# A pair-convolution and expert kernel: mask in the projection multiply, resident first-layer weights, fewer fillers before the mix

### What is the reference?

```python
zn = ln(ln_c(x));  zm = z_mask[..., None]            # four gated projections, 128 -> 64
ab_k = sig(zn @ Wg_k + bg_k) * (zn @ W_k + b_k) * zm     # k = 1, 2, 3
pp, lp, ip = the same gated projections of ln(protein_pair), ln(l_pair), ln(inter_pair), without zm
block = einsum('bikc,bkjc->bijc', pp, ab1) + einsum('bikc,bjkc->bijc', ab2, lp) + ab3 * ip
x = x + sig(zn @ Wend + bend) * (ln(block) @ Wsum + bsum) * zm
t = ln(x)                                            # feed-forward: 2 of 8 experts for the whole image
logits = mean(t, tokens) @ Wr + br                   # softmax, capped, softmax, the top 2, softmax
h_e = gelu(t @ W1[e] + b1[e]);  y = sum_e w_e * (h_e @ W2[e] + b2[e])
x = x + ln(y + t) * gamma + beta                     # ln here without affine
```

### What was edited?

Three parts. In the x pass, GpSimd's mask multiply is gone; VectorE makes two scalar_tensor_tensor instructions of 192 columns in place of one tensor_tensor of 384, with the mask as a scalar of the token. In front of the mix, 22 fillers stand in place of 30. At the feed-forward's begin, the first x tiles, the small parameters and all eight experts' W1 are loaded during the mix's last block, group 0 is normed at the mix's end, VectorE reads the picked expert's number and splits W1 out of the resident copy, only W2 is loaded after the pick, the router's chain is reordered and shortened, and the ring of normed groups has 4 places for 2.

```diff
 # projection, GpSimd
-                    if i == 0:
-                        pool.wait_ge(gated, NG_A * n + G + 1)
-                        ...
-                        nc.gpsimd.tensor_tensor(gates, gates, zm, ALU.mult).then_inc(masked, 1)
 # projection, VectorE
-                    if i == 0:
-                        dve.wait_ge(masked, (TPB // 2) * n + g + 1)
-                    else:
-                        dve.wait_ge(gated, NG_A * n + G + 1)
+                    dve.wait_ge(gated, NG_A * n + G + 1)
...
-                        v.tensor_tensor(out, z[:, :, 0:3 * HID]..., gate..., ALU.mult).then_inc(multiplied, 1)
+                        for k in range(size):
+                            zm = s["mask"][:, bass.ds(TPB * n + t0 + k, 1)]
+                            ins = v.scalar_tensor_tensor(out[:, k], z[:, k, 0:3 * HID]..., zm, gate[:, k]..., ALU.mult, ALU.mult)
+                        ins.then_inc(multiplied, 1)
 # mix, SyncE, before the slots of the last block
+                sp.wait_ge(projected, PAIRS * blocks)
+                for k in range(len(CHUNKS)):
+                    sp.wait_ge(stored[0][k], 16)
+                    load_x2(sp, d, s, 0, k)
+                sp.wait_ge(x2_made, PAIRS * blocks)
+                sp.dma_start(s["w1_all"], d["W1e"].rearrange("e c f -> c e f")).then_inc(s["w1_loaded"], 16)
 # mix, TensorE
-            keep_busy(nc, s, psW[:, 1, 0:P], 30)
+            keep_busy(nc, s, psW[:, 1, 0:P], 22)
 # mix, VectorE, at the end
+            dve.wait_ge(coefs2_ready, 2 * NBLK)
+            v.reduce_sum(s["shift_sum"][:], s["coef_2"][:, 1, :], AX.X).then_inc(s["summed_shift"], 1)
+            dve.wait_ge(s["x2_loaded"][0], 16)
+            for i in range(4):
+                norm_x2(nc, s, 0, 0, i)
 # feed-forward, after the pick
-        eng.dma_start(s["w1"][:, k * FF:(k + 1) * FF], d["W1e"][at]...).then_inc(w1_loaded[k], 16)
-        eng.dma_start(w2_raw[:, half_of(k), :], d["W2e"][at]...).then_inc(w2_loaded[k], 16)
+        for k in range(2):
+            sp.dma_start(w2_raw[:, half_of(k), :], d["W2e"][expert(sp, k)]...).then_inc(w2_loaded[k], 16)
 # feed-forward, VectorE
-            route["vector_first"](dve, norm_first)
-            split_low(0)
-            route["vector_biases"](dve)
-            route["split_weights"](dve, 0)
-            route["split_weights"](dve, 1)
+            route["vector_first"](dve, norm, split_low)
+            dve.wait_ge(route["chosen_made"], 1)
+            first = route["expert"](dve, 0)
+            route["vector_picks"](dve)
+            dve.wait_ge(s["w1_loaded"], 16)
+            route["split_weights"](dve, 0, first)
+            route["vector_b1"](dve)
+            route["split_weights"](dve, 1, route["expert"](dve, 1))
+            route["vector_pair"](dve)
             split_low(1)
+            route["vector_weights"](dve)
+            norm_all(2)
             route["vector_last"](dve)
+            norm_all(3)
 # feed-forward, TensorE
-            route["tensor_first"](pe)
             turn(0)
+            route["tensor_logits"](pe)
             turn(1)
-            route["tensor_late"](pe)
+            route["tensor_picks"](pe)
```

More of the change, by code:

```diff
@@ L460, in project_phase @@
         turned, copied, projected = sem("turned"), sem("copied"), sem("projected")
-        gated, masked, multiplied = sem("gated"), sem("masked"), sem("multiplied")
+        gated, multiplied = sem("gated"), sem("multiplied")
         stored = [sem("stored_ab"), sem("stored_pp"), sem("stored_lp")]
@@ L765, in body @@
                         gate = gate[:, 0:size * 3 * HID].rearrange("p (t c) -> p t c", t=size)
-                        v.tensor_tensor(out, z[:, :, 0:3 * HID].rearrange("p t (g c) -> p t g c", c=CC),
-                                        gate.rearrange("p t (g c) -> p t g c", c=CC), ALU.mult).then_inc(multiplied, 1)
+                        for k in range(size):
+                            zm = s["mask"][:, bass.ds(TPB * n + t0 + k, 1)]
+                            ins = v.scalar_tensor_tensor(out[:, k], z[:, k, 0:3 * HID].rearrange("p (g c) -> p g c", c=CC), zm,
+                                                         gate[:, k].rearrange("p (g c) -> p g c", c=CC), ALU.mult, ALU.mult)
+                        ins.then_inc(multiplied, 1)
                     else:
@@ L789, in _ @@
                 stats_of(0, 1, t)
+            dve.wait_ge(mask_made, 1)
             all_blocks(body)
@@ L1094, in slot, with load_parameters, load_into_even @@
                             load_tiles(sp, x_in[:, par], d["x"], n + 2, loaded_x[par][k], (lo, hi))
-            all_pairs(slot)
+            def load_parameters():
+                sp.dma_start(s["wr"][:], d["Wr"]).then_inc(s["route_loaded"], 16)
+                sp.dma_start(s["br"][:], d["br"].rearrange("(o e) -> o e", o=1)).then_inc(s["route_loaded"], 16)
+                sp.dma_start(s["b1_all"][:], d["b1e"]).then_inc(s["biases_loaded"], 16)
+                sp.dma_start(s["b2_all"][:], d["b2e"]).then_inc(s["biases_loaded"], 16)
+                for k in ("gamma", "beta"):
+                    sp.dma_start(s[k][:], d[k].rearrange("(o c) -> o c", o=1).broadcast_to([P, CH])).then_inc(s["affine_loaded"], 16)
+            def load_into_even(blocks):
+                sp.wait_ge(projected, PAIRS * blocks)
[4 more added lines that the diff above has]
+                sp.dma_start(s["w1_all"], d["W1e"].rearrange("e c f -> c e f")).then_inc(s["w1_loaded"], 16)
+            load_parameters()
+            for m in range(NBLK // 2):
+                for par in range(2):
+                    if (m, par) == (NBLK // 2 - 1, 1):
+                        load_into_even(NBLK - 1)
+                    for j in range(PAIRS):
+                        slot(m, par, j)
             for par in range(2):
@@ L1317, in route_parts @@
     E = EXPERTS
-    wr, br = sb("wr", [CH, E]), sb("br", [1, E])
-    shift_sum = sb("shift_sum", [P, 1])
+    wr, br, b1_all, b2_all = s["wr"], s["br"], s["b1_all"], s["b2_all"]
     mean, mean_col = sb("mean_rows", [P, CH]), sb("mean_col", [CH, 1])
[L1321 to L1325, removed]
+    exps, capped, exps_2, rank, index = (sb(k, [1, E]) for k in ("router_exps", "router_capped", "router_exps_2", "router_rank", "expert_index"))
@@ L1326, in route_parts @@
+    top, less_top, total, share, less_top_2, total_2, share_2 = (
+        sb(k, [1, 1]) for k in ("top", "less_top", "total", "share", "less_top_2", "total_2", "share_2"))
+    gap, gap_exp, gap_sum, probe = (sb(k, [1, 1]) for k in ("gap", "gap_exp", "gap_sum", "table_probe"))
+    above, below = sb("router_above", [1, E, 2, E]), sb("router_below", [1, E, E])
+    pick, marked, found = sb("router_picks", [1, 2, E]), sb("router_marked", [1, 2, 2, E]), sb("router_found", [1, 2, 2])
     pick_col, pick_w, b2_weights = sb("pick_col", [E, 2]), sb("pick_w", [E, 2]), sb("b2_weights", [E, P])
-    chosen, w_pair = sb("chosen", [1, 2], I32), sb("w_pair", [1, 2])
@@ L1328, in route_parts @@
-    chosen_f, val = sb("chosen_f", [1, 2]), sb("chosen_val", [1, 2])
-    w_col = sb("w_col", [P, 2])
+    chosen, w_pair, w_col = sb("chosen", [1, 2], I32), sb("w_pair", [1, 2]), sb("w_col", [P, 2])
     w2_raw = sb("w2_raw", [P, NCHUNK, CH])
[L1331 to L1335, removed]
+    loaded, biases_loaded, affine_loaded = s["route_loaded"], s["biases_loaded"], s["affine_loaded"]
@@ L1336, in route_parts @@
+    below_made, own, own_a, probe_made = sem("below_made"), sem("dve_own_r"), sem("act_exp"), sem("probe_made")
+    mean_made, turned, mean_kept, logits = (sem(k) for k in ("mean_made", "mean_turned", "mean_kept", "logits"))
     max_made, probs_ready, gap_made, picks_made, chosen_made = (
         sem(k) for k in ("max_made", "probs_ready", "gap_made", "picks_made", "chosen_made"))
-    w1_loaded, w2_loaded = ([sem(f"{name}_loaded_{k}") for k in range(2)] for name in ("w1", "w2"))
+    w2_loaded = [sem(f"w2_loaded_{k}") for k in range(2)]
@@ L1344, in route_parts @@
+    w1_made, w2_made, b1_made, b2_made = (sem(k) for k in ("w1_made", "w2_made", "b1_made", "b2_made"))
     half_of = lambda k: slice(k * FF // P, (k + 1) * FF // P)
[L1346 to L1351, removed]
@@ L1353, in sync @@
-    def sync(sp):
[L1354 to L1362, removed]
@@ L1364, in scalar, with expert, scalar_table @@
-    def scalar(act):
+    def expert(eng, k):
+        return bass.ds(eng.value_load(chosen[0:1, k:k + 1], min_val=0, max_val=E - 1), 1)
+    def sync(sp):
+        sp.wait_ge(chosen_made, 1)
+        for k in range(2):
+            sp.dma_start(w2_raw[:, half_of(k), :], d["W2e"][expert(sp, k)].rearrange("o (c p) d -> p (o c) d", p=P)
+                         ).then_inc(w2_loaded[k], 16)
+    def scalar_table(act, function):
+        nc.scalar.activation(probe[:], s["ones"][0:1, 0:1], function).then_inc(probe_made, 1)
@@ L1370, in scalar, with scalar_last, gpsimd_first @@
+    def scalar_last(act):
+        act.wait_ge(probs_ready, 2)
```

(97 more changed lines are left out.)

118 lines of the change are left out of this document (41 added, 77 removed).

### What did one profiled run look like?

One profiled execution on the slowest core, in us unless ns is written; L12 is line 12 of the kernel. 1 busy time (PEld: TensorE's weight loads), 2 busy tenths in 40 slices (PEclk: granted clock), 3 DMA queues, 4 the chain that ended last, 5 costly groups with the idle time before them and its releaser, 6 DMA issues. The chain is left out here.

```text
span 1387.2 us, 32119 instructions
## 1 busy us (share of the span) xinstructions
PE 1350.3 (97%) x10164; PEld 1161.8 (84%) x10164; DVE 1173.0 (85%) x3582; ACT 997.1 (72%) x2327; POOL 1007.0 (73%) x1558
## 2 busy tenths in 40 slices
PE   8999999999999999999999999999999999999995
PEld 6877788777887788999977777799999999999994
DVE  7988999888899895777699998777888888888897
ACT  3888888888888888665477776446776677777774
POOL 4999999999999899555399997435555555555574
PEclk9999999999999999999999999999999999999998
DMA  9999999999999999898799994312223222222213
GB/s 224 227 251 261 254 233 261 259 258 234 243 262 246 249 247 271 297 326 312 210 293 335 330 332 172 96 31 62 79 75 92 65 88 77 77 77 77 82 56 91
DMA packets 357527, 267.47 MB, mean 193 GB/s; under 512 B 60432, under 2 KB 332722, under 8 KB 357362
## 3 DMA queue, kind: packets, MB, share of 16 engines
q1 hardware_dynamic: 355800, 264.76, 70.0%
q10 hardware_dynamic: 1290, 0.46, 0.2%
q0 software_dynamic: 272, 0.21, 0.1%
HBM read 171.02 MB, written 94.37 MB: 191 GB/s over the span
## 5 line engine op out<-in xcount | busy, mean ns | idle before, releaser
L1619 ACT ACTIVATE hT<-psH_d,b 128x512 f32<-128x512 f32 x288 | 197.3, 689 | 148.1 <-PE psH_d L1659 148.1
L696 PE MATMUL psZ_a<-w_all,xT_a 128*128 128x128 f32 x1728 | 230.2, 276 | 0.7 <-DVE high_lp L772 0.5
L696 PE MATMUL psZ_a<-w_all,xT_block 128*128 128x384 f32 x576 | 212.7, 492 | 6.8 <-DVE low_ab L766 6.4
L696 PEld LDWEIGHTS psZ_a<-w_all,xT_a 128*128 128x128 f32 x1728 | 209.8, 192 | 4.0 <-ACT xT_a L604 2.4
L620 ACT ACTIVATE sig_a<-psZ_a 128x256 f32<-128x256 f32 (+1 forms) x360 | 153.8, 427 | 81.0 <-PE psZ_a L696 45.8
L632 POOL TENSOR_SCALAR shared<-shared,coefs_early 128x128 f32<-128x128 f32 x468 | 205.0, 458 | 0.0
L1310 DVE TENSOR_SCALAR shared<-shared,coef 128x128 f32<-128x128 f32 x288 | 189.4, 717 | 1.6 <-POOL xh_b L1693 1.6
L683 PE MATMUL psT_a<-ident,shared 128*128 128x128 f32 x1152 | 185.0, 273 | 2.4 <-issue 2.1
L1686 POOL TENSOR_TENSOR u_d<-u_d,gamma 128x512 f32<-128x512 f32 x72 | 93.4, 1298 | 127.0 <-ACT u_d L1602 120.1
L683 PEld LDWEIGHTS psT_a<-ident,shared 128*128 128x128 f32 x1152 | 140.9, 142 | 52.0 <-issue 26.8
L1693 POOL TENSOR_TENSOR xh_b<-shared,b 128x512 f32<-128x512 f32 x72 | 93.5, 1299 | 89.5 <-DVE ffn_sum L1755 88.4
(11 more groups left out here) (238 smaller groups left out, 3170.9 us busy)
## 6 DMA issues: line engine op xcount, KB each, us to landing
shared<-in_x_dram SPq DMA_DIRECT2D x48, 512.0 KB, 6.9
scratch_xT<-xT_block SPq DMA_DIRECT2D x36, 512.0 KB, 5.4
shared<-scratch_xT SPq DMA_DIRECT2D x36, 512.0 KB, 6.2
scratch_x<-x_c SPq DMA_DIRECT2D x36, 512.0 KB, 5.4
shared<-scratch_x SPq DMA_DIRECT2D x36, 512.0 KB, 3.6
shared<-in_x_dram SPq DMA_DIRECT2D x48, 256.0 KB, 5.6
shared<-L_conv_protein_pair_dram SPq DMA_DIRECT2D x24, 512.0 KB, 7.8
shared<-in_L_conv_l_pair_dram SPq DMA_DIRECT2D x24, 512.0 KB, 8.8
```

Of the source, the lines that this page charges most:

```text
L696: ins = nc.tensor.matmul(out, turned_x(G, i, t0, size)[:, j * P:j * P + P], rhs[i], start=True, stop=True)
L1619: nc.scalar.activation(hT[:, S % 2, f, :], psH[:, f, :], ACT.Gelu, bias=s["b1"][:, f:f + 1]).then_inc(gelued, 1)
```

### How fast was the old version?

| | |
|---|---|
| time, median of 3 runs | 1390.44 us (1388.6 to 1393.8) |
| the profiled execution's own time, and its span | 1388.95 us, 1387.2 us |
| granted TensorE clock, mean | 0.994 |
| busy: PE, VectorE (DVE), ScalarE (ACT), GpSimd (POOL) | 1350.3, 1173.0, 997.1, 1007.0 us |
| one block of the projection, start of an x pass to the next | 43.8 us |
| busy in the stretch 75 to 120 us (projection): PE, DVE, POOL | 44.38, 40.94, 42.12 us of 45 |
| mask multiplies on GpSimd (L653), 144 of them | 119.5 us busy, 830 ns each |
| stages: triangle ends, mix ends, first matmul of feed-forward group 0 | about 682, 868.3, 881.2 us |

### Faster or slower?

Faster: a run takes 1.5% less time than it did.

The kernel after takes 1368.5 us (median of four, 1367.4 to 1373.2) against 1390.5 us before (1388.6 to 1393.8): a ratio of 0.9845, 95% interval 0.9829 to 0.9861, so it is faster by 22.0 us in the medians and by 1.55% in the ratio.

A forecast was written before the change was run, and what follows sets the result against it. The prediction took TensorE as nearly full in the projection, VectorE close behind. Savings of 7 (projection), 1.2 (mix's begin) and 5.5 us (feed-forward's begin) sum to 13.7, so 1390.4 us becomes about 1377, between 1363 and 1391.

The forecast's parts named there:

- 7 us from the projection: Projection: moving the mask off GpSimd was expected to save 0.6 us from each of 12 blocks, 7 us.
- about 1 us of room a block: Projection: TensorE's own work was put about 1 us under the 43.8 us that a block takes.
- GpSimd's norms come earlier: Projection: GpSimd was to fall idle by 119.5 us, so its norms would come earlier.
- VectorE's wait, with which the forecast began: Projection: VectorE waited 20.1 us in all for GpSimd's masked gates, part reaching TensorE; the change was to remove this.
- less disturbed: Projection: with GpSimd idle by 119.5 us, the coefficient chain was to be less disturbed; no separate size given.
- VectorE's added work: Projection: two 192-column instructions at 0.70 us against 0.55, 21 us more, about what the waits give back.
- The forecast's strongest way to a slower kernel: X pass: instructions of 0.45 us or more, 12 blocks lose 1.5 us each, about 1402 us; slower by over 0.5%: 0.08.
- The fillers in front of the mix: Before the mix: eight fewer fillers are 1.9 us shorter, GpSimd's norms then set the start, saving 1.2 us.
- The feed-forward's begin: Feed-forward's begin: with W1 resident the first matmul starts some 5 us earlier; 5.5 us taken with the shorter router chain.
- The read of the expert's number: Feed-forward's begin: this read, about 1 us, and a split of about 0.7 us were all to remain before the first matmul.

The follow-up runs named there:

- the 64-byte shift: The kernel after with 64 bytes of unused SBUF in front of the shared buffer, no instruction changed; 1372.5 us, ratio 0.9877 to before.

### Why was the prediction right, and where a step of it missed?

The forecast was 1377 us, between 1363 and 1391; the kernel took 1368.5. The direction held, and the gain was 22.0 us for the 13.7 forecast.

**The main cause.** The projection ends 17.4 us earlier in the profiled execution. Two things do it. The larger is that GpSimd no longer multiplies the gates by the mask. Moved to VectorE alone, the projection became 12.3 us shorter; put back alone into the kernel after, it became 14.7 us longer (549.0 us for 534.3). The usual block takes 43.79 us in both kernels with the mask on GpSimd, and 42.47 in the kernels without a multiply there whose buffers lie on a multiple of 64 bytes; off it the shortest block is still 42.46 to 42.57. The other is that the change moved the large SBUF buffers onto a multiple of 64 bytes. That is worth 2.7 us with the mask on GpSimd (551.7 to 549.0) and 5.1 with it moved alone (539.4 to 534.3, by 32 unused bytes in front of them). The same 32 bytes in the kernel after, which take them off the multiple, cost 11.6 us there and 18.3 us in all. Off the multiple some blocks last longer, by up to 3.1 us; on it none behind the first lasts over 0.3 us longer.

**The step that failed: 7 us from the projection.** The forecast took 0.6 us from each of 12 blocks; the usual block became 1.33 us shorter. It took TensorE as nearly full, with about 1 us of room a block, and VectorE as close behind. It let GpSimd's norms come earlier without a price, and missed that GpSimd's queue was full too: in 470 us of the projection GpSimd was busy for 437 and waited 31 for the sigmoid it was to mask, and its norms never waited for their coefficients. A multiply of the same size and place on GpSimd that VectorE never waits for took the kernel after from 1368.5 to 1378.2 us, and its block from 42.47 to 43.33, against 1380.2 and 43.78 with the true mask and VectorE's wait. So the larger part of the price was what the multiply and its wait held up in GpSimd's queue and stretched on VectorE, and the smaller VectorE's wait, with which the forecast began. In one block of before, the groups came at the same distances as after, most 1.51 us in the x pass, but for four delays of 0.24, 0.52, 0.11 and 0.09 us in it and one of 0.37 in the next pass: together the 1.33 us. The multiply that nobody waits for brings back 0.86 us of delay. The coefficient chain, taken as "less disturbed" and given no price, was part of it: one of its instructions fell from 817 to 345 ns. The forecast also left the buffers' addresses out altogether; they are not in the kernel's loop but in the list of tensors that the diff changes. They explain 2.7 to 5.1 us of the 17.4, and nothing of the shorter usual block.

**VectorE's added work.** The forecast had 0.70 us for two instructions of 192 columns against 0.55 for one of 384, and 21 us in all. They take 409 ns each and about 0.73 us as a pair, and cost nothing: with the mask left out and the single multiply, the kernel took the same 1368.5 us. VectorE's busy time stayed as it was (1173.0 us before, 1173.5 after), since its other instructions are no longer stretched: the same 3723 take 1189.9 us beside the multiply that nobody waits for. The forecast's strongest way to a slower kernel, VectorE as the limit of the x pass, did not come: a group takes 1.51 us there.

**The fillers in front of the mix.** 22 fillers for 30 were to save 1.2 us. From the stage's first instruction to the first turn it is 5.93 us for 7.19, so 1.26; over the mix 0.8 us remain.

**The feed-forward's begin.** The resident W1 and the shorter router chain were to save 5.5 us. From the fillers near the mix's end to the first matmul of group 0 it is 13.0 us for 18.3, so 5.3. The read of the expert's number took about 1.1 us (the pick ends at 859.6, the split begins at 860.7), as the step assumed. With this part and the fillers alone, the kernel took 1380.2 us, 10.7 less than the before runs beside it; 2.7 us of these are the projection's, where only the addresses differ.

**What was given back.** Of the 17.4 us, 4.2 were lost right behind the projection: 2.2 in the wait for its last stores and the operands' loads, and 2.0 in the triangle. TensorE was idle 2.7 us in front of the triangle for 0.6 before, and its clock fell to the 1.2 GHz level (0.50 granted from 540 to 545 us, 0.89 over the 30 us around it). With the idle time filled, the clock stayed at 2.4 GHz and the kernel took 1370.2 us, no less. So the clock isn't the reason for the triangle's 2.0 us. From the projection's end to the mix's fillers, the three kernels with a multiply on GpSimd take 131.1 to 132.3 us and the eight without one 135.5 to 137.7, at either clock and at all placements. VectorE's first wait in the triangle for a load of what the projection stored is 6.9 us for 4.6 before. That these loads set the pace is not shown; the reason is open.

**Which multiple counts.** With the mask on VectorE, three placements on a multiple of 64 bytes end the projection at 534.2 to 534.3 us, wherever they lie within 256 bytes; those 32 above one end it at 539.4 and 545.9, and at 538.2 where only the projection's own buffers were moved. The Trainium skill, DMA: Bandwidth & Descriptors, section "How a descriptor splits into AXI transactions", says that a descriptor which does not start on a multiple of 256 bytes fetches unused bytes. These placements do not sort by that rule: the input tiles of the kernel after start 192 above a multiple of 256, and are as fast as those of the 64-byte shift, which start on one. The buffers that are stored from, the side that a transfer fetches, start on a multiple of 256 in the one and 64 above it in the other.

### What carries over to other kernels?

Before an elementwise step is given to the engine that seems free, add that engine's busy time and its waits, and look whether its other work still waits for its inputs: here GpSimd's didn't, and a multiply whose result nobody read cost 10 us. When a diff adds or drops tensors, compare the start addresses of all buffers that transfers read or write; here a multiple of 64 bytes was what they needed, and an unused tensor of 32 bytes is a cheap test. And where a trace shows several engines within some per cent of full, as TensorE and VectorE here, compare the length of single groups: most ran at TensorE's pace already, and five delayed ones a block held the whole gain.

### What did the runs show that had not been expected?

- 32 bytes in front of the SBUF buffers, with no instruction changed, cost 18.3 us of 1368.5 (1.3%), and half-megabyte loads took 6.8 us to land for 5.8 (5.8 to 6.5 in the kernels on the multiple, 6.8 to 7.2 off it).
- Moving only the projection's own buffers, those that are stored from among them, made the loads of x land later too: 6.9 us for 5.8, at unchanged target addresses.
- Two kernels with buffers off the multiple spread widely from run to run: 1377.5 to 1390.7 us and 1382.6 to 1392.2 us in ten runs each, where the kernels on it stayed within 1.6 to 5.8 us in four. But the kernel before, also off it, stayed within 3.6 us in seven runs on one chip and 8.4 in thirteen on another, so this is a weak hint.
